# A graph network on one core: edge stages written out, picked groups placed by a list

## The chip, the cores and the metric

The kernel runs on one core of a Trainium2 chip. The metric is the time of one execution on the device, in microseconds (us). Five engines work side by side, each with its own stream of instructions: TensorE (PE), VectorE (DVE), ScalarE (ACT), GpSimd (POOL) and SyncE (SP). They meet only at semaphores.

## The reference

There are 3125 nodes with 128 features each and 53125 edges (25000 drawn ones in both directions and 3125 loops), sorted by their target. Three layers gather over the edges. Cut to what matters:

```python
# first layer: weighted sums over the edges, then a linear map
out = x + segment_sum(norm * x[src], dst) + segment_sum(norm * x[dst], src)
x = x + relu(out @ W.T + b)
# two further layers, each:
h = layer_norm(x)
m = einsum(concat(h[dst], h[src]), W_pre) + b_pre
aggs = concat(mean(m), min(m), max(m), std(m))      # per dst
x = x + (concat(h, aggs, aggs*amp, aggs*att) @ W_post + b_post) @ W_lin + b_lin
x = x + gelu(layer_norm(x) @ W1 + b1) @ W2 + b2
```

In the kernel the per-target part of each message is added after the aggregation, so that an edge stage needs for each edge one row of a table in DRAM, the row of its source node.

## The kernel before, in words

Each of the three layers has an edge stage (`q` = 0, 1, 2). The edges lie as 128 partitions by K = 416 columns; four columns are a group (`G` = 4), so a stage has 104 groups. The work of a stage, for each group:

- **POOL** (L510 to L525) fetches the rows: one indirect DMA for each column, 128 rows of 512 bytes, into one of `RING` = 8 slots of the tile `rows`. It may reuse a slot when the group that was in it has been scanned (stage 0) or lifted (stages 1 and 2).
- **ACT**, in stages 1 and 2 only, lifts a group (L704 to L716): three instructions write its negative, a copy and its square to one of two PSUM buffers. Group n may be lifted when group n-2 has been scanned.
- **DVE** scans (`scan_phase`, L1250 to L1286): a running minimum, maximum, sum and sum of squares along the columns, which restarts where the target changes. That is one instruction a column in stage 0 and two in stages 1 and 2 (L1272 and L1278, half of the state each).
- **SP** stores the state of each scanned group to DRAM (L478 to L491), 256 KB a group in stage 0 and 1 MB in the others; there are `R` = 4 state slots.

One group in eight, the last of each turn (`PICK` = 7), isn't fetched but picked by PE. The table lies in SBUF as well, split into three bf16 parts (`split_table`). For each of its 25 blocks of 128 nodes a match matrix of 128x512 says which of the group's 512 sources is which node of the block, and PE multiplies it with the block: 12 matmuls a block (4 columns by 3 parts), all summed in the PSUM bank `ps_c` (`pull`, L888 to L908). Of the 25 match matrices DVE makes 19, one instruction each (L1247, 3 slots), placed one after each column from column 4 of a turn on (`AFTER_V`), and ACT makes 6, two instructions each (L641 and L644, 2 slots). Both compare against the picked group's sources, which SP loads to `spread` by a broadcast DMA and ACT copies to PSUM (L634). So a stage has 13 turns of 8 groups, 91 fetched groups and 13 picked ones; the turns are hardware loops (`Fori`) on SP, ACT, PE and DVE, and written out on POOL.

After a stage a short chain follows: the last states cross the partitions, one row for each partition is mended in DRAM, and POOL fetches the state at each node's last edge for the dense part of the layer. The next stage's first fetch waits for the last store of its table.

Of the kernel before, what the change touches and what calls it, by code (L numbers as in the profile page):

```python
# [35 lines left out]
P = 128  # L36
# [8 lines left out]
TURNS = K // (G * RING)  # L45
# [12 lines left out]
assert K == ITERS * G * R and K == TURNS * G * RING and RING % R == 0 and NB % U == 0  # L58
# [47 lines left out]
def graph_layers(nc, x, src, dst, W, b0, ln1_g, ln1_b, W_pre, b_pre, W_post, b_post, W_lin, b_lin,  # L106
                 ln2_g, ln2_b, W1, b1, W2, b2, out):
    with ExitStack() as ctx:
# [8 lines left out]
        picks = nc.dram_tensor("picks", ((TURNS + 1) * G, P), F16).ap()  # L117
# [71 lines left out]
        rows = sb("rows", [P, RING, G, D])  # L189
# [11 lines left out]
        spread = sb("spread", [P, G * P], F16)  # L201
# [13 lines left out]
        nst = rows[:].rearrange("p r g f -> p r (g f)")  # L215
# [37 lines left out]
        pulled_to = ps_c.rearrange("p (j f) -> p j f", j=G)  # L253
# [39 lines left out]
        gathered = [sem(f"gathered{g}") for g in range(RING)]  # L293
# [13 lines left out]
        spread_in = sem("spread_in")  # L307
# [84 lines left out]

        def per_step(q):
            return 1 if q == 0 else 2
# [20 lines left out]
        def _(sp):  # L415
# [25 lines left out]

            sp.wait_ge(blank, 2)
# [4 lines left out]
            for q in range(PHASES):  # L447
# [19 lines left out]
                if q == 0:  # L467
                    sp.wait_ge(picks_a, 1)
                    sp.dma_start(picks[0:TURNS * G], scaled[0:TURNS * G, 0].bitcast(F16)[:, 0:P]
                                 ).then_inc(picks_st, 16)  # L470
                    sp.dma_start(picks[TURNS * G:], scaled[0:G, 0].bitcast(F16)[:, 0:P]
                                 ).then_inc(picks_st, 16)
                    sp.wait_ge(picks_st, 32)
                    turns_of = picks.rearrange("(i j) p -> i (j p)", j=G)
                    sp.dma_start(spread[:], turns_of[0:1].to_broadcast([P, G * P])
                                 ).then_inc(spread_in, 16)
                view = states[q][0:P * K].rearrange("(p k) f -> p k f", k=K)
                inc = G * per_step(q)  # L478
                with sp.Fori(0, TURNS) as i:
                    for s in range(RING):  # L480
                        g = s % R
                        sp.wait_ge(scanned, i * (RING * inc) + (scanned_before(q) + (s + 1) * inc))
                        piece = state[:, g, :, 2 * D:3 * D] if q == 0 else state[:, g]
                        sp.dma_start(view[:, bass.ds(i * (RING * G) + s * G, G), :], piece
                                     ).then_inc(stored[g], 16)
                        if s == PICK - 1:
                            sp.wait_ge(matched_a, i * len(PICK_A) + (q * TURNS + 1) * len(PICK_A))
                            sp.dma_start(spread[:], turns_of[bass.ds(i + 1, 1)].to_broadcast(
                                [P, G * P])).then_inc(spread_in, 16)
# [7 lines left out]
        def _(pool):  # L497
# [11 lines left out]
            for q in range(PHASES):  # L509
# [6 lines left out]
                for n in range(GROUPS):  # L516
                    if n % RING == PICK:
                        continue
                    if n >= RING and q == 0:
                        pool.wait_ge(scanned, (n - RING + 1) * G)  # L520
                    elif n >= RING:
                        pool.wait_ge(lifted, (q - 1) * GROUPS + n - RING + 1)
                    for j in range(G):
                        k = n * G + j
                        pool.indirect_dma_start(  # L525
                            rows[:, n % RING, j], None, table[q],
                            bass.IndirectOffsetOnAxis(ap=src_i[:, k:k + 1], axis=0)
                        ).then_inc(gathered[n % RING], 16)
# [26 lines left out]
        def _(act):  # L555
# [39 lines left out]
            for l in range(LAYERS):  # L595
# [4 lines left out]
                for j in range(DM // P):  # L600
# [8 lines left out]
            nc.scalar.copy(scaled[0:TURNS * G, 0].bitcast(F16)[:, 0:P], ps_o[0][0:TURNS * G, 0:P]  # L609
                           ).then_inc(picks_a, 1)  # L610
# [19 lines left out]
            def spread_turn(q, i):  # L630

                act.wait_ge(matched_v, i * len(PICK_V) + (q * TURNS * len(PICK_V) + 1))
                act.wait_ge(spread_in, i * 16 + 16 * (q * TURNS + 1))
                nc.scalar.copy(ps_s[:, 0:G * P // 2], spread[:].bitcast(F32)).then_inc(spread_a, 1)  # L634

            def match(q, i, u):

                b = PICK_A[u]
                turn = i * len(PICK_A) + q * TURNS * len(PICK_A)
                act.wait_ge(used_a, turn + (u + SLOTS_A - 1))  # L640
                nc.scalar.activation(turned[:, u % 2], spread[:], ACT.Square,  # L641
                                     bias=node_h[:, b:b + 1]).then_inc(square_a, 1)
                act.wait_ge(square_a, turn + (u + 1))
                nc.scalar.activation(match_a[:, u % SLOTS_A], turned[:, u % 2], ACT.Relu,  # L644
# [21 lines left out]
            with act.Fori(0, TURNS) as i:  # L666
                spread_turn(0, i)
                for u in range(len(PICK_A)):
                    match(0, i, u)
# [30 lines left out]
            for l in range(LAYERS):  # L700
# [3 lines left out]
                with act.Fori(0, TURNS) as i:  # L704
                    for g in range(RING):
# [333 lines left out]
        def _(dve):  # L1039
# [14 lines left out]
            def after(ins):  # L1054
                return mark(ins)
# [481 lines left out]
```

## Time and profile before

| | us |
|---|---|
| median of 3 runs (1864.81 to 1867.97) | 1867.06 |
| the profiled execution's own time | 1871.99 |
| its span in the profile | 1870.2 |
| PE busy, 13511 matmuls | 1114.0 |
| DVE busy, 3957 instructions | 1376.1 |
| ACT busy, 1654 instructions | 907.5 |
| POOL busy, 1184 instructions | 1136.8 |

Times within the profile count from the start of the span. Busy time is the time in which an engine had an instruction under way; instructions of DVE and ACT overlap by part of their length, so that start times, not durations, give the pace. The words after an idle time name what ended it. "Issue" is time in which nothing was waited for that the profile shows.

### The profile page before, as it was taken

The page shows a single profiled execution, that of the slowest core. Times are in us where ns is not written, and L with a number is a line of the kernel's source. Part 1 is how long each engine was busy: PE and PEld are TensorE (multiplying, and loading weights), DVE is VectorE, ACT ScalarE, POOL GpSimd, SP SyncE. Part 2 cuts the span into 40 slices and gives each one's busy share as a digit, 9 for nine tenths or more (in the row PEclk, how much of TensorE's full clock was granted, in tenths as well). Part 3 has the DMA queues.
Part 4 walks back from the last instruction along what each step waited for, and adds up shares of the span by engine and source line. Part 5 has one row for each costly group of instructions (what it writes and reads, how often), then busy time and mean ns, then how long its engine had stood idle before and what let it go on. Part 6 is the DMA issues. An engine that isn't in the chain of part 4 may idle for free.

```text
span 1870.2 us, 43308 instructions
## 1 busy us (share of the span) xinstructions
PE 1114.0 (60%) x13511; PEld 973.0 (52%) x13511; DVE 1376.1 (74%) x3957; ACT 907.5 (49%) x1654; POOL 1136.8 (61%) x1184
## 2 busy tenths in 40 slices
PE   3376556556555456557556558945664655664688
PEld 1365555556423346546546447634654654654576
DVE  7465544554446799999989937869999999997472
ACT  5332122132133566556556537435655656654563
POOL 1777777777650777777777541037777777774400
PEclk8588778788756778878878859977887887887699
DMA  4454444444411587887888741027778778777401
GB/s 125 110 138 115 116 116 118 116 117 115 110 40 50 186 321 293 297 301 294 296 298 297 287 140 45 13 70 255 287 290 310 288 287 312 287 291 270 124 24 36
DMA packets 157479, 354.54 MB, mean 190 GB/s; under 512 B 32380, under 2 KB 105981, under 8 KB 130799
## 3 DMA queue, kind: packets, MB, share of 16 engines
q1 hardware_dynamic: 113695, 265.93, 38.5%
q0 software_dynamic: 40128, 87.57, 18.1%
q10 hardware_dynamic: 3600, 0.40, 0.2%
q8 instruction: 22, 0.36, 0.1%
q14 instruction: 34, 0.28, 0.0%
HBM read 101.26 MB, written 252.53 MB: 189 GB/s over the span
## 4 chain that ended last, share of the span: by engine, by line
POOL 42%; issue 19%; PE 14%; DVE 9%; ACT 7%; DMA 7%; DVEq 1%; ACTq 1%; SPq 0%; POOLq 0%
POOL rows L525 41%; DMA rows<-table,src_i 4%; PE ps L905 3%; PE ps L974 2%; PE ps L963 2%; DVE state L1272 2%; PE ps L1003 2%; PE ps L883 1%; DVE state L1278 1%; PE ps L1013 1%; ACT turned L787 1%; DVE state L1286 1%; DVE match_v L1247 1%; DMA states<-state 1%; PE ps L930 1%
## 5 line engine op out<-in xcount | busy, mean ns | idle before, releaser
L525 POOL DMA_INDIRECT rows<-table,src_i x1092 | 1053.5, 965 | 521.3 <-issue 321.5
L905 PE MATMUL ps<-second,match_v 128*128 128x128 bf16 x8892 | 649.0, 234 | 82.0 <-DVE match_v L1247 80.7
L905 PEld LDWEIGHTS ps<-second,match_v 128*128 128x128 bf16 x8892 | 578.4, 106 | 132.0 <-DVE match_v L1247 117.9
L1272 DVE SCALAR_TENSOR_TENSOR state<-state,lim,ps 128x256 f32<-128x256 f32 x832 | 393.8, 473 | 52.3 <-ACT ps L716 47.3
L1278 DVE SCALAR_TENSOR_TENSOR state<-state,keep,ps 128x256 f32<-128x256 f32 x832 | 394.8, 475 | 0.0
L1247 DVE TENSOR_SCALAR match_v<-ps,node_f 128x512 bf16<-128x512 f16 x741 | 354.5, 478 | 16.4 <-PE ps L905 16.1
L902 PE MATMUL ps<-second,nothing 128*128 128x512 bf16 x39 | 23.7, 608 | 501.9 <-DVE match_v L1247 501.9
L902 PEld LDWEIGHTS ps<-second,nothing 128*128 128x128 bf16 x39 | 4.0, 104 | 515.3 <-DVE match_v L1247 515.3
L1286 DVE SCALAR_TENSOR_TENSOR state<-state,keep,rows 128x128 f32<-128x128 f32 x364 | 126.5, 348 | 183.3 <-DMA rows<-table,src_i 170.3
L641 ACT ACTIVATE turned<-spread,node_h 128x512 f32<-128x512 f16 x234 | 166.9, 713 | 174.6 <-PE ps L905 172.1
L714 ACT ACTIVATE ps<-rows 128x512 f32<-128x512 f32 x182 | 108.0, 594 | 220.1 <-DMA rows<-table,src_i 134.8
L905 PE MATMUL ps<-second,match_a 128*128 128x128 bf16 x2808 | 206.3, 226 | 0.0
L905 PEld LDWEIGHTS ps<-second,match_a 128*128 128x128 bf16 x2808 | 177.9, 102 | 0.0
L644 ACT ACTIVATE match_a<-turned,ones 128x512 bf16<-128x512 f32 x234 | 168.9, 722 | 7.6
L548 POOL DMA_INDIRECT rows<-states,end_i x75 | 73.2, 977 | 70.3 <-DVE state L1411 40.2
L634 ACT COPY ps<-spread 128x256 f32<-128x256 f32 x39 | 14.2, 363 | 193.3 <-DMA spread<-picks 193.2
L716 ACT ACTIVATE ps<-rows 128x512 f32<-128x512 f32 x182 | 107.7, 592 | 0.0
L715 ACT COPY ps<-rows 128x512 f32<-128x512 f32 x182 | 103.8, 570 | 0.0
L1003 PE MATMUL ps<-wt,turned 128*128 128x96 f32 x400 | 65.2, 314 | 13.6 <-ACT turned L787 9.9
L1003 PEld LDWEIGHTS ps<-wt,turned 128*128 128x128 f32 x400 | 56.6, 219 | 24.4 <-ACT turned L787 24.4
L760 ACT ACTIVATE state<-ps,b1c 128x512 f32<-128x512 f32 (+1 forms) x56 | 35.3, 641 | 56.3 <-PE ps L963 55.3
L1013 PE MATMUL ps<-ident,state 128*128 128x128 f32 x200 | 36.0, 310 | 37.1 <-ACT state L739 37.1
(242 smaller groups left out, 1105.3 us busy)
## 6 DMA issues: line engine op xcount, KB each, us to landing
states<-state SPq DMA_DIRECT2D x208, 1024.0 KB
states<-state SPq DMA_DIRECT2D x104, 256.0 KB
rows<-table,src_i POOLq DMA_INDIRECT x1092
spread<-picks SPq DMA_DIRECT2D x40, 128.0 KB, 5.3
table<-second SPq DMA_DIRECT2D x12, 256.0 KB, 2.3
table<-own SPq DMA_DIRECT2D x5, 320.0 KB, 3.5
out<-cur SPq DMA_DIRECT2D x6, 256.0 KB, 2.3
rows<-states,end_i POOLq DMA_INDIRECT x75, 3.6
```

What stands on the lines that cost most here:

```text
L525: pool.indirect_dma_start(rows[:, n % RING, j], None, table[q], bass.IndirectOffsetOnAxis(ap=src_i[:, k:k + 1], axis=0)).then_inc(gathered ...
L641: nc.scalar.activation(turned[:, u % 2], spread[:], ACT.Square, bias=node_h[:, b:b + 1]).then_inc(square_a, 1)
L644: nc.scalar.activation(match_a[:, u % SLOTS_A], turned[:, u % 2], ACT.Relu, bias=ones[:, 0:1], scale=-1.0).then_inc(matched_a, 1)
L714: nc.scalar.mul(lift[g % 2][:, 0], source, -1.0)
L715: nc.scalar.copy(lift[g % 2][:, 1], source)
L716: nc.scalar.square(lift[g % 2][:, 2], source).then_inc(lifted, 1)
L905: last = nc.tensor.matmul(pulled_to[:, j], chosen[:, j * P:(j + 1) * P], split[:, b, c], start=False, stop=False)
L1003: last = nc.tensor.matmul(ps_m[n % 2][:, t * 3 * FIN:(t + 1) * 3 * FIN], turned[:, n % 3, t * P:(t + 1) * P], wt[:, l, t], start=True, sto ...
L1247: nc.vector.tensor_scalar(match_v[:, t % SLOTS_V], spread_p, node_f[:, b:b + 1], None, ALU.is_equal).then_inc(matched_v, 1)
L1272: nc.vector.scalar_tensor_tensor(out=state[:, g, j, 0:2 * D].rearrange("p (a f) -> p a f", a=2), in0=state[:, pg, pj, 0:2 * D].rearrange(" ...
L1278: nc.vector.scalar_tensor_tensor(out=state[:, g, j, 2 * D:4 * D].rearrange("p (a f) -> p a f", a=2), in0=state[:, pg, pj, 2 * D:4 * D].rea ...
L1286: nc.vector.scalar_tensor_tensor(out=state[:, g, j, 2 * D:3 * D], in0=state[:, pg, pj, 2 * D:3 * D], scalar=keep[:, bass.ds(k, 1)], in1=pu ...
```

## The change

The turns are gone: all three edge stages are written out group by group on DVE, ACT and SP, with constants in place of loop registers. Which groups are picked follows from a list:

- Stage 0 picks 19 groups, every fifth, the last of the stage among them (13, 18, ..., 103). Stages 1 and 2 pick 16, every sixth (13, 19, ..., 103). Before, each stage picked 13.
- In stage 0 the picked groups rotate over three PSUM banks (`ps_c` and both of `ps_o`); in the others there is `ps_c` alone. PE's `pull` keeps a loop, over three picks in stage 0 and one in the others.
- ACT makes 8 of the 25 match matrices and DVE 17; both have 4 slots. `spread` has two buffers.
- DVE's matches for a pick begin 10 groups ahead of it in stage 0, and 6 groups and two columns ahead in stages 1 and 2, one after each column. ACT's stand behind the lifts of the groups 6 to 2 ahead of the picked one: two, two, two, one and one.
- `rows` has 11 slots, and only fetched groups take one.
- The list of picked sources needs a second piece (DVE, one more PE transpose and ACT copy, and another store), since stages 0 and 1 pick different groups.

The core of the diff:

```diff
-PICK = RING - 1
-PICK_A = [3, 6, 10, 14, 18, 22]
+EVERY = (5, 6, 6)
+PICKS = (19, 16, 16)
+PICK_A = [2, 5, 8, 11, 14, 17, 20, 23]
-SLOTS_V, SLOTS_A = 3, 2
-AFTER_V = {4 + t: t for t in range(len(PICK_V))}
-AFTER_A = {1: [0, 1], 2: [2], 3: [3], 4: [4], 5: [5]}
+SLOTS_V, SLOTS_A = 4, 4
+SLOTS = 11
+HANDED = (10, 6)
...
+        def pick_at(q, n):
+            p, left = divmod(n - (GROUPS - 1 - (PICKS[q] - 1) * EVERY[q]), EVERY[q])
+            return p if 0 <= p < PICKS[q] and left == 0 else None
...
 # POOL
-                for n in range(GROUPS):
-                    if n % RING == PICK:
-                        continue
-                    if n >= RING and q == 0:
-                        pool.wait_ge(scanned, (n - RING + 1) * G)
+                for m, n in enumerate(fetched[q]):
+                    slot, _ = fetch_of(q, n)
+                    if m >= SLOTS and q == 0:
+                        pool.wait_ge(scanned, (fetched[q][m - SLOTS] + 1) * G)
...
 # ACT, stages 1 and 2
-                with act.Fori(0, TURNS) as i:
-                    for g in range(RING):
+                for n in range(GROUPS):
...
+                    if (p := pick_at(q, n + 1 + HANDED[1])) is not None:
+                        spread_turn(picks_before(q) + p)
+                    for d, some in enumerate(([0, 1], [2, 3], [4, 5], [6], [7])):
+                        if (p := pick_at(q, n - d + HANDED[1])) is not None:
+                            for u in some:
+                                match(picks_before(q) + p, u)
...
 # PE, pull
+                if q == 0:
+                    pe.wait_ge(scanned, i * (step * EVERY[0] * G) + (p * EVERY[0] + 1) * G)
+                else:
+                    pe.wait_ge(lifted, i * (step * EVERY[q]) + (
+                        (q - 1) * GROUPS + picked_group(q, p) - EVERY[q] + 1))
...
 # DVE
+            def due(q, k):
+                for t in range(NV):
+                    n, left = divmod(k - t + (2 if q else 0), G)
+                    if left == 0 and (p := pick_at(q, n + HANDED[min(q, 1)])) is not None:
+                        return picks_before(q) + p, t
+                return None
...
-                with dve.Fori(0, TURNS) as i:
-                    for s in range(RING):
+                for n in range(GROUPS):
```

## Rows read from the trace of the kernel before

**Rows 1.** Windows of the three edge stages: busy us (count), PEclk, DMA share, GB/s.
```profile
79.00:509.00 430.00, 262.17 (x3926) 249.60 (x3926) 224.91 (x652) 112.06 (x164) 323.16 (x341) 0.82 0.46 118
604.00:1076.00 472.00, 270.95 (x3927) 245.87 (x3928) 433.88 (x1084) 282.12 (x483) 349.38 (x364) 0.79 0.79 286
1246.00:1720.00 474.00, 270.04 (x3926) 244.76 (x3926) 435.49 (x1087) 282.29 (x483) 351.97 (x364) 0.79 0.78 285
```

**Rows 2.** Chain that ended last, whole span, shares by line.
```profile
by line: POOL rows L525 41.2%; issue 18.9%; DMA rows<-table,src_i 4.3%; PE ps L905 3.3%; PE ps L974 2.5%; PE ps L963 2.3%; DVE state L1272 2.2%; PE ps L1003 1.9%; PE ps L883 1.4%; DVE state L1278 1.3%; PE ps L1013 1.1%; ACT turned L787 1.0%
```

**Rows 3.** Timeline of POOL: first and last fetch of each stage (start, length, instruction).
```profile
44.10 1.11 POOL L525 DMA_INDIRECT rows<-table,src_i  x1 [39.26 <-DMA table<-own]
...
504.82 0.94 POOL L525 DMA_INDIRECT rows<-table,src_i  x1 [0.30 <-issue]
...
603.89 1.15 POOL L525 DMA_INDIRECT rows<-table,src_i  x1 [45.47 <-DMA table<-second]
...
813.35 0.94 POOL L525 DMA_INDIRECT rows<-table,src_i  x1 [0.30 <-issue]
...
1063.05 0.94 POOL L525 DMA_INDIRECT rows<-table,src_i  x1 [0.30 <-issue]
...
1244.97 4.78 POOL L525 DMA_INDIRECT rows<-table,src_i  x1 [104.65 <-DMA table<-second]
...
1707.66 0.94 POOL L525 DMA_INDIRECT rows<-table,src_i  x1 [0.30 <-issue]
```

**Rows 4.** Timeline of DVE: end of stage 0, and stage 1.
```profile
510.11 1.79 DVE L1286 SCALAR_TENSOR_TENSOR state<-state,keep,ps 128x128 f32<-128x128 f32 x4
...
804.81 0.47 DVE L1272 SCALAR_TENSOR_TENSOR state<-state,lim,ps 128x256 f32<-128x256 f32 x1
...
805.59 0.48 DVE L1247 TENSOR_SCALAR match_v<-ps,node_f 128x512 bf16<-128x512 f16 x1
...
830.26 0.48 DVE L1278 SCALAR_TENSOR_TENSOR state<-state,keep,ps 128x256 f32<-128x256 f32 x1
830.87 0.48 DVE L1272 SCALAR_TENSOR_TENSOR state<-state,lim,ps 128x256 f32<-128x256 f32 x1
...
1046.37 0.48 DVE L1272 SCALAR_TENSOR_TENSOR state<-state,lim,ps 128x256 f32<-128x256 f32 x1 [2.14 <-ACT ps L716]
...
1075.36 0.48 DVE L1278 SCALAR_TENSOR_TENSOR state<-state,keep,ps 128x256 f32<-128x256 f32 x1
```

**Rows 5.** Waits of DVE in stage 1, then stage 2: total us, times, longest.
```profile
DVE state L1272 <- ACT ps L716: 20.9, 18, 2.5
...
DVE state L1272 <- ACT ps L716: 26.4, 21, 2.5
```

**Rows 6.** Chain that ended last, in order of time: a late landing before group 97.
```profile
1038.08 6.32 DMA rows<-table,src_i
```

**Rows 7.** Timeline of ACT in stage 1: a match, a lift, and a lift waiting for rows.
```profile
802.65 0.71 ACT L641 ACTIVATE turned<-spread,node_h 128x512 f32<-128x512 f16 x1
...
804.02 0.58 ACT L714 ACTIVATE ps<-rows 128x512 f32<-128x512 f32 x1
...
805.05 0.59 ACT L716 ACTIVATE ps<-rows 128x512 f32<-128x512 f32 x1
...
816.05 0.60 ACT L714 ACTIVATE ps<-rows 128x512 f32<-128x512 f32 x1 [1.60 <-DMA rows<-table,src_i]
```

**Rows 8.** Timeline of PE: one picked group of stage 0, from start to end.
```profile
105.41 0.61 PE L902 MATMUL ps<-second,nothing 128*128 128x512 bf16 x1 [5.83 <-DVE match_v L1247]
105.81 3.83 PE L905 MATMUL ps<-second,match_v 128*128 128x128 bf16 x36
...
112.16 2.17 PE L905 MATMUL ps<-second,match_v 128*128 128x128 bf16 x36
...
124.22 0.38 PE L908 MATMUL ps<-second,nothing 128*128 128x512 bf16 x1
```

**Rows 9.** Windows of PE alone, 4 to 8 us after a picked group's end: PEclk, DMA, GB/s.
```profile
828.00:832.00 4.00, 0.00 (x0) 0.69 0.95 334
```

More of the change, by code:

```diff
@@ L44 @@
 RING = 8
-TURNS = K // (G * RING)
 GROUPS = K // G
@@ L468, in _ @@
                     sp.wait_ge(picks_a, 1)
[L469 to L472, printed above, removed]
+                    for h in range(2):
+                        w = PICKS[h] * G
+                        sp.dma_start(picks[h * PICKS[0] * G:h * PICKS[0] * G + w],
+                                     scaled[0:w, h].bitcast(F16)[:, 0:P]).then_inc(picks_st, 16)
@@ L608, in _ @@
             act.wait_ge(picks_t, 1)
-            nc.scalar.copy(scaled[0:TURNS * G, 0].bitcast(F16)[:, 0:P], ps_o[0][0:TURNS * G, 0:P]
-                           ).then_inc(picks_a, 1)
+            for h in range(2):
+                w = PICKS[h] * G
+                last = nc.scalar.copy(scaled[0:w, h].bitcast(F16)[:, 0:P],
+                                      ps_o[0][0:w, h * P:(h + 1) * P])
+            last.then_inc(picks_a, 1)
             act.wait_ge(small_in, n_small)
@@ L665, in _ @@
             split_table(0)
[L666 to L669 removed]
+            act.wait_ge(codes, 1)
+            for p in range(PICKS[0]):
+                spread_turn(p)
+                for u in range(NA):
+                    match(p, u)
             for s in range(NQ + 4):
@@ L910, in _ @@
-            pull(0)
+                whole = to.rearrange("p j f -> p (j f)")
+                if q == 0:
+                    pe.wait_ge(scanned, i * (step * EVERY[0] * G) + (p * EVERY[0] + 1) * G)
+                else:
+                    pe.wait_ge(lifted, i * (step * EVERY[q]) + (
+                        (q - 1) * GROUPS + picked_group(q, p) - EVERY[q] + 1))
+                for b in range(NB):
+                    if b in PICK_A:
+                        u = PICK_A.index(b)
+                        pe.wait_ge(matched_a, i * (step * NA) + (c * NA + u + 1))
+                        chosen, used = match_a[:, u % SLOTS_A], used_a
+                    else:
+                        u = PICK_V.index(b)
+                        pe.wait_ge(matched_v, i * (step * NV) + (c * NV + u + 1))
+                        chosen, used = match_v[:, u % SLOTS_V], used_v
+                    if b == 0:
+                        nc.tensor.matmul(whole, nothing[:], some, start=True, stop=False)
+                    for j in range(G):
+                        for c3 in range(3):
+                            last = nc.tensor.matmul(to[:, j], chosen[:, j * P:(j + 1) * P],
+                                                    split[:, b, c3], start=False, stop=False)
+                    last.then_inc(used, 1)
@@ new lines, in pull, with pull_stage @@
+                nc.tensor.matmul(whole, nothing[:], some, start=False, stop=True).then_inc(pulled, 1)
+            def pull_stage(q):
+                step = len(pulled_to[q])
+                with pe.Fori(0, PICKS[q] // step) as i:
+                    for p in range(step):
+                        pull(q, i, step, p, pulled_to[q][p])
+                for p in range(PICKS[q] - PICKS[q] % step, PICKS[q]):
+                    pull(q, 0, step, p, pulled_to[q][p % step])
+            pe.wait_ge(fold_tc, 2)
```

255 lines of the change are left out of this document (132 added, 123 removed).

## The prediction, made before the changed kernel was seen

> **What bounds the kernel now.** I read the chain that ended last first. POOL's row fetches hold 41% of it and "issue" another 19% [rows 2]; these belong together, since each fetch is 0.94 us long and 0.30 us of "issue" stands before it [rows 3]. So most of the time is a line of fetches that follow each other without a wait. The timeline of POOL gives its pace: 364 fetches a stage, the first at 44.10 and the last at 504.82 in stage 0, 603.89 to 1063.05 in stage 1, 1244.97 to 1707.66 in stage 2 [rows 3]. Undisturbed, one takes 0.94 + 0.31 = 1.248 us (the starts of sixteen neighbours in a row lie so far apart), and 363 steps make 453.2 us; what is left over, 7.5, 6.0 and 9.5 us, are a few long ones near a stage's start.
>
> Next the windows by stage. In stage 0 DVE is busy for 225 of 430 us and ACT for 112: POOL alone sets the time. In stages 1 and 2 DVE is busy for 434 of 472 and 435 of 474 us [rows 1]. The timeline of DVE says why: the step from one instruction to the next is 0.39 us, for scan and match alike (two steps from 804.81 to 805.59), and from 1046.37 to 1075.36 stand 56 scan instructions and 19 matches without a gap, 74 steps of 0.392 us [rows 4]. A stage has 832 + 13 x 19 = 1079 of them, 423 us. It runs from 626.76 to 1075.84, 449 us, and waits for lifted rows for 20.9 us in it, 26.4 in stage 2 [rows 5]. So in stages 1 and 2 POOL is the limit (28 fetches in eight groups, 34.9 us) and DVE is 2.4 us a turn behind it (83 steps, 32.5 us). That small distance decides what the change is worth there.
>
> **Stage 0.** 19 picks in place of 13 take away 6 groups, 24 fetches of 1.248 us: 30.0 us. What must hide: a period is now five groups with 16 fetches, 20.0 us.
> - DVE: 19 x 17 = 323 matches against 247, 76 more at 0.39, makes 225 + 30 = 255 us in some 400. Hidden.
> - ACT: a match is 1.37 us (802.65 to 804.02, its two instructions) [rows 7]; eight and the copy of the sources are 11.3 us of 20. Hidden.
> - PE: a picked group in which it hardly waited lasted from 105.41 to 124.60, 19.2 us: the first three blocks at 1.22 us each after 5.8 us of idleness, the others at 0.67 us (36 matmuls in 2.0 us) [rows 8]. Without the slow start it is 17.6 us. So PE needs 17.6 to 19.2 us of every 20.0, the narrowest cover in this stage. What helps is the lead: the matches begin ten groups ahead and end six groups ahead of their use, and three banks let PE start before the last pick has been scanned. Even at 20.5 us a pick it would be 19 x 0.5 = 10 us late at the end, out of some 20 us of lead. I price PE at nothing; if the cover is gone it is the first rival.
> - SP gets one more kind of wait between its stores, for ACT's matches of the pick before. Those are done two groups or more earlier, so the state stores behind it in SP's queue are not held. Two source buffers in place of one take away ACT's wait for the load, which cost nothing.
> - Head of the stage: six more small DVE instructions (about 1.2 us), a transpose, a copy of 0.26 us and a store. DVE then waits 15 us for ACT, and ACT for its loads; the first fetch doesn't wait for any of them. Nothing, at most 1.5 us.
> - Eleven slots: POOL hardly waited on eight. Nothing.
> The last fetched group is again the one before the last, so the tail (504.82 to 511.9) [rows 3, 4] stays. Stage 0: -30.0 us, bounds -15 and -31.
>
> **Stages 1 and 2.** Three more picks take away 12 fetches, 15.0 us of POOL's line. But DVE gets 16 x 17 = 272 matches for 247: 1104 steps, 432.8 us. In a period of six groups DVE needs 48 + 17 = 65 steps, 25.5 us, and POOL 20 fetches, 25.0 us. DVE is now the limit, by half a microsecond, and the gain is cut to what its waits were.
>
> The first pick is group 13, so groups 0 to 12 are all fetched, at 5.0 us each, while DVE scans one in 3.1 us: it must wait until group 12. That group's last fetch is the 52nd, at 603.9 + 51 x 1.248 + 6.0 = 673.5. From a fetch's start to the scan I have two rows: 813.35 to 816.05 and then a lift of 1.6 us, 4.3 us in all; and 1038.08 to 1046.37, 8.3 us, behind a stretch in which stores of 1 MB crowd the DMA engines [rows 3, 4, 6, 7]. DVE so begins group 12 at 677.8 or 681.8. Behind it stand 736 scan instructions and 255 matches, 991 steps, 388.5 us: the end is at 1066.3 or 1070.3, against 1075.84. Stage 1 gains 9.5 or 5.5. In stage 2 the 52nd fetch starts at 1245.0 + 63.6 + 9.5 = 1318.1, the end is at 1710.9 or 1714.9 against 1720.23: 9.3 or 5.3. The landing before group 12 is of the short kind (fetches set the pace, few stores), but in the first periods POOL has no lead yet (it grows by 0.5 us a period), and a late landing can cost a wait again. I take 6.5 each, 13.0 for both. POOL's own end, 15 us earlier, leaves group 102 ready at about 1056, 7 us before it is used.
>
> What must hide here:
> - ACT: a lift is 1.6 us and two matches 2.7 us [rows 7], together 4.4 us in a group of 4.7 us (12 steps). In all 128 matches for 78, 50 x 1.37 = 69 us more than the 282 busy now [rows 1], 351 of some 440. It fits, with 0.3 us to spare in the groups with two matches; the four slots take away its waits for PE.
> - PE: 25 blocks by 17 columns of 1.18 us, 0.80 us a block against 0.67 at full clock. Five columns, 3.9 us, lie between the last match and the lift that needs the result; the last block and the closing matmul take 1.1 us of these.
> - The turn's end: DVE shows 0.61 in place of 0.39 us at a loop's return (830.26 to 830.87) [rows 4], 12 x 0.2 = 2.6 us a stage; written out it goes. I leave it inside the range.
> A rule speaks to the loops. The row above shows 0.2 us for DVE's return. The Trainium skill (Runtime: NRT & Kernel Launch, Instruction fetch mechanics) says that a taken branch to a target outside the small instruction window forces a fetch before execution goes on, while straight code is fetched ahead. By that rule the written-out DVE and ACT streams lose nothing, and PE's body of three picks in stage 0 may stall six times at its return; such a stall would fall on the slack above, so the sum stays and PE's rival becomes a little likelier.
>
> **The sum.** 30.0 + 6.5 + 6.5 = 43.0 us. On the profiled execution's own time it is 1871.99 - 43.0 = 1829.0; the median shown is 4.9 us below that execution, so 1867.06 - 43.0 = 1824 us. Bounds of the parts: gain of 15 + 5.3 + 5.5 = 26 (1841) to 31 + 12 + 12 = 55 (1812).
>
> **The rivals.**
> - PE's clock. The granted clock is 0.79 to 0.82 over a stage [rows 1], and 0.69 four to eight microseconds after a pick [rows 9]; it is at its lower level, 1.2 GHz, when a pick begins and at 2.4 GHz from the fourth block on. For it: PE has 10% or less to spare in stage 0. Against it: the gaps between picks shrink from about 12 us to 2 to 5. It decides from about 0.9 us a block on in stages 1 and 2. At 1.22 us throughout a pick would take 31.3 us: 19 x 31.3 + 82 ends stage 0 at 677 in place of 512, and 16 x 31.3 each stage of the others 80 us later: 2190 us.
> - Late hand-over in stages 1 and 2, the one that ends on the other side. Each pick is handed over in the order match, pull, lift, scan, and ACT has 0.3 us to spare where it makes two matches. If DVE waits w us at each of the 32 picks, the gain is 43 - 32w; it is gone at w = 1.3, and at 2.5 us, the longest wait that DVE has now [rows 5], the time is 1867 - 43 + 80 = 1904. For it: one bank, so PE can't start the next pick before the last is lifted. Against it: the previous pick is lifted while DVE is two columns from the next first match.
> - No gain in stages 1 and 2: DVE's 25 added matches (10 us) and its waits stay as they are. Then 1837.
> - All goes well: short landings, no turn ends, and stage 1 and 2 gain 10 to 12 each: 1812.
>
> **How the numbers follow.** My forecast (1817 to 1833) has 0.62; nothing gained in stages 1 and 2 (1833 to 1845) 0.13; the better case (1807 to 1817) 0.09; a hand-over that is late by 0.6 to 1.2 us a pick (1845 to 1863) 0.07; within 0.2% of 1867, which is about what a measurement of this kernel can tell from no change, 0.03; later still, or the clock, 0.06. Faster is 0.91, same 0.03, slower 0.06. The range from 1811 to 1847 leaves out less than 0.2.
>
> **What would show it.** Stage 0: 340 fetches still 1.248 us apart, the last near 475, and DVE ending near 482. Stages 1 and 2: 352 fetches, the last 15 us earlier than now counted from the first, DVE with hardly a wait from group 13 on and 0.392 us a step, its end 439 to 444 us after its start. PE: a pick lasts 17 to 20 us in stage 0, at a higher granted clock than 0.8. It is wrong if POOL waits for scanned or lifted groups, if DVE's matches wait for PE, if DVE waits for ACT at each picked group, or if a step of DVE is longer than 0.392 us in the written-out code.

## The result, and the profile after

The changed kernel takes 1810.47 us (median of 4 runs, 1809.18 to 1811.8) against 1866.05 us for the one before on the same chip: a ratio of 0.9701, interval 0.9685 to 0.9718. The gain is 55.6 us where 43.0 was forecast, and 1810.5 lies just under the range given (1811 to 1847). The direction and the mechanism held; the size was short by a quarter, mostly because two terms were too small: the gain of stages 1 and 2, and the stretches around the stages, which were put at nothing.

The page of the changed kernel: its span, its busy times, and the shares of the chain that ended last.

```profile
span 1807.4 us, 45047 instructions
PE 1261.3 (70%) x17047; PEld 1166.5 (65%) x17136; DVE 1418.4 (78%) x4089; ACT 1136.2 (63%) x2015; POOL 1086.1 (60%) x1136
DVE 44%; POOL 18%; PE 15%; issue 10%; ACT 6%; DMA 5%; ACTq 0%; DVEq 0%; POOLq 0%; another core or an unknown queue 0%
```

The chain has changed hands: the fetches held 41% of it and "issue" 19 [rows 2], now VectorE holds 44%.

The three edge stages in windows (busy us and count of PE, PE weight loads, DVE, ACT, POOL; then PEclk, DMA share, GB/s), to be read against [rows 1]:

```profile
43.00:482.00 439.00, 342.60 (x5724) 335.67 (x5749) 265.19 (x757) 219.04 (x331) 327.63 (x340) 0.90 0.47 126
570.00:1033.00 463.00, 306.66 (x4803) 299.90 (x4835) 442.12 (x1110) 348.93 (x586) 337.47 (x352) 0.84 0.80 292
1197.00:1660.00 463.00, 308.38 (x4804) 303.28 (x4836) 446.38 (x1118) 349.23 (x586) 337.69 (x352) 0.83 0.80 291
```

There are 340 and twice 352 fetches, PE is busier in all three, and its granted clock rose from 0.82 to 0.90 in stage 0.

POOL's timeline, first and last fetch of each stage, answers [rows 3]:

```profile
43.60 1.11 POOL L554 DMA_INDIRECT rows<-table,src_i  x1 [38.77 <-DMA table<-own]
...
473.60 0.94 POOL L554 DMA_INDIRECT rows<-table,src_i  x1 [0.30 <-issue]
...
570.00 1.41 POOL L554 DMA_INDIRECT rows<-table,src_i  x1 [44.62 <-DMA table<-second]
...
1013.50 0.94 POOL L554 DMA_INDIRECT rows<-table,src_i  x1 [0.30 <-issue]
...
1197.35 1.39 POOL L554 DMA_INDIRECT rows<-table,src_i  x1 [102.78 <-DMA table<-second]
...
1641.09 0.94 POOL L554 DMA_INDIRECT rows<-table,src_i  x1 [0.31 <-issue]
```

VectorE's timeline: the two last groups of stage 0 (four columns each), the last two times it waits for lifted rows in stage 1, and that stage's last scan, to be read against [rows 4, 5].

```profile
476.10 1.51 DVE L1355 SCALAR_TENSOR_TENSOR state<-state,keep,rows 128x128 f32<-128x128 f32 x4 [3.42 <-DMA rows<-table,src_i]
477.74 1.50 DVE L1355 SCALAR_TENSOR_TENSOR state<-state,keep,ps 128x128 f32<-128x128 f32 x4
...
630.93 0.48 DVE L1341 SCALAR_TENSOR_TENSOR state<-state,lim,ps 128x256 f32<-128x256 f32 x1 [1.24 <-ACT ps L752]
...
644.04 0.48 DVE L1341 SCALAR_TENSOR_TENSOR state<-state,lim,ps 128x256 f32<-128x256 f32 x1 [0.85 <-ACT ps L752]
...
1031.99 0.47 DVE L1347 SCALAR_TENSOR_TENSOR state<-state,keep,ps 128x256 f32<-128x256 f32 x1
```

From 644.04 to 1032.46 VectorE doesn't wait once: 388.4 us for the 991 steps that the prediction counted behind group 12, 0.392 us each. The last fetch starts 19.0 us before the last scan's end where it was 12.8 before: POOL now runs ahead.

Cutting the span at each stage's first fetch and last scan gives, in us (the two traces of before and of after are of separate executions, the second pair taken for the experiments below):

| | before | before, second | after | after, second |
|---|---|---|---|---|
| head | 44.1 | 43.9 | 43.6 | 43.9 |
| stage 0 | 467.8 | 468.7 | 435.6 | 436.4 |
| between 0 and 1 | 92.0 | 91.7 | 90.8 | 89.4 |
| stage 1 | 472.0 | 471.6 | 462.5 | 462.8 |
| between 1 and 2 | 169.1 | 169.0 | 164.9 | 166.5 |
| stage 2 | 475.3 | 472.0 | 461.9 | 461.6 |
| behind 2 | 150.0 | 150.6 | 148.2 | 148.7 |

Stage 0 gave 32.2 us, stage 1 9.2, stage 2 11.9 (means of the two traces each), and the stretches around them, whose code no edit touches, some 7. These add up to 60, not to the 55.6 of the medians: the traced executions lie 62.8 and 58.1 us apart. So the parts say where the gain lies, and their sum is some 5 us more than a usual execution gains.

### The profile page after: what moved, and what is told of

Read it like the earlier page. It is cut to its first block, busy times and chain, and to the rows that moved or that the text cites. A ratio compares the mean times of both kernels' runs of the same rounds, so it can differ in the third digit from the quotient of the medians.

```text
span 1807.4 us, 45047 instructions
## 1 busy us (share of the span) xinstructions
PE 1261.3 (70%) x17047; PEld 1166.5 (65%) x17136; DVE 1418.4 (78%) x4089; ACT 1136.2 (63%) x2015; POOL 1086.1 (60%) x1136
## 4 chain that ended last, share of the span: by engine, by line
DVE 44%; POOL 18%; PE 15%; issue 10%; ACT 6%; DMA 5%; ACTq 0%; DVEq 0%; POOLq 0%; another core or an unknown queue 0%
POOL rows L554 17%; DVE state L1341 15%; DVE state L1347 13%; DVE match_v L1306 12%; PE ps L951 5%; DMA rows<-table,src_i 3%; PE ps L1029 3%; PE ps L1018 2%; PE ps L1058 2%; PE ps L923 1%; DVE state L1355 1%; PE ps L1068 1%; ACT turned L825 1%; PE ps L985 1%; ACT second L766 1%
## 5 line engine op out<-in xcount | busy, mean ns | idle before, releaser
L554 POOL DMA_INDIRECT rows<-table,src_i x1044 | 1002.8, 961 | 503.4 <-issue 304.2
L951 PE MATMUL ps<-second,match_v 128*128 128x128 bf16 x10404 | 723.4, 229 | 338.8 <-DVE match_v L1306 259.0
L951 PEld LDWEIGHTS ps<-second,match_v 128*128 128x128 bf16 x10404 | 656.7, 103 | 45.8 <-DVE match_v L1306 32.4
L1306 DVE TENSOR_SCALAR match_v<-ps,node_f 128x512 bf16<-128x512 f16 x867 | 413.2, 477 | 46.3 <-PE ps L951 45.7
L951 PE MATMUL ps<-second,match_a 128*128 128x128 bf16 x4896 | 358.9, 226 | 6.7 <-ACT match_a L679 6.7
L679 ACT ACTIVATE match_a<-turned,ones 128x512 bf16<-128x512 f32 x408 | 294.5, 722 | 55.8 <-PE ps L951 43.0
L951 PEld LDWEIGHTS ps<-second,match_a 128*128 128x128 bf16 x4896 | 308.8, 102 | 7.8 <-ACT match_a L679 7.7
L674 ACT ACTIVATE turned<-spread,node_h 128x512 f32<-128x512 f16 x408 | 289.1, 709 | 0.0
L1355 DVE SCALAR_TENSOR_TENSOR state<-state,keep,rows 128x128 f32<-128x128 f32 x340 | 117.8, 347 | 100.0 <-DMA rows<-table,src_i 97.3
L1018 PE MATMUL ps<-scratch,w 128*128 128x512 f32 (+1 forms) x112 | 49.2, 559 | 5.7 <-ACT scratch L787 2.6
```

The lines of the kernel that those rows point to most:

```text
L554: pool.indirect_dma_start(rows[:, slot, j], None, table[q], bass.IndirectOffsetOnAxis(ap=src_i[:, k:k + 1], axis=0)).then_inc(gathered[slo ...
L674: nc.scalar.activation(turned[:, m % 2], spread[:, c % 2], ACT.Square, bias=node_h[:, b:b + 1]).then_inc(square_a, 1)
L679: nc.scalar.activation(match_a[:, m % SLOTS_A], turned[:, m % 2], ACT.Relu, bias=ones[:, 0:1], scale=-1.0).then_inc(matched_a, 1)
L951: last = nc.tensor.matmul(to[:, j], chosen[:, j * P:(j + 1) * P], split[:, b, c3], start=False, stop=False)
L1306: nc.vector.tensor_scalar(match_v[:, t % SLOTS_V], spread_p, node_f[:, b:b + 1], None, ALU.is_equal).then_inc(matched_v, 1)
L1355: nc.vector.scalar_tensor_tensor(out=state[:, g, j, 2 * D:3 * D], in0=state[:, pg, pj, 2 * D:3 * D], scalar=keep[:, k:k + 1], in1=source[: ...
```

## The experiments

Each kernel ran beside the one before; ratios are to that one on its own chip.

**Is the stretch between the stages the change's?** `before_again` is the kernel before, unedited.

> The kernel before once more, for a second trace. The profiled execution of before lasted 1871.99 us, 6 us over the median of its timed runs. Theory A: the parts that no edit touches (head, the stretches between the stages, tail; together 7.8 us shorter in the trace of after) are as short in this second trace as in after, within 2 us, and its stage 2 begins with a first fetch of about 1.4 us, not 4.8. Rival B: the change shortens these parts (by what it leaves in the queues or buffers); then this trace shows them as long as the first one did: 92.0 us between stages 0 and 1, 169.1 between 1 and 2, 150.0 at the end.

Its first fetches of stage 2 (timeline of POOL), and the end of its stage 1 in the chain of waits:

```profile
1244.86 1.06 POOL L525 DMA_INDIRECT rows<-table,src_i  x1 [104.33 <-DMA table<-second]
1246.22 1.10 POOL L525 DMA_INDIRECT rows<-table,src_i  x1 [0.30 <-issue]
```

```profile
1076.04 5.57 DMA states<-state
...
1082.39 0.94 POOL fixrow L533
```

Both were half right. The 4.8 us first fetch [rows 3] belonged to one execution: it made stage 2 3.3 us longer there. The head and the stretches repeat within 0.6 us here; how far they repeat in the written-out kernels is told under `after_again`. The second fence says where to look: after the last scan the last state store takes 5.6 us to land, and the mending fetch waits for it. In the changed kernel's chain it is this:

```profile
1032.49 3.83 DMA states<-state
...
1037.09 0.94 POOL fixrow L562
```

**The form without the picks.** `all_eight` keeps everything of the change but picks one group in eight.

```diff
-EVERY = (5, 6, 6)
-PICKS = (19, 16, 16)
+EVERY = (8, 8, 8)
+PICKS = (13, 13, 13)
-HANDED = (10, 6)
+HANDED = (6, 6)
-                    p = pick_at(q, n + (8 if q == 0 else 6))
+                    p = pick_at(q, n + 6)
```

(PE's wait for the previous lift is one group later too, here and in the next.)

> The written-out kernel with its rings, three banks and 8 blocks on ScalarE, but with one group in eight picked in all three stages, 13 each, as before. Theory A (the gain is fetches taken from GpSimd, and in stages 1 and 2 what VectorE lets through): 91 fetched groups a stage as before, GpSimd sets the pace again, the time is that of before less 0 to 4 us (1862 to 1866), and VectorE waits for lifted rows more than before, since it has 26 matches fewer a stage. Rival B (writing out and deeper rings bring a part by themselves): 1850 or less.

1855.3 against 1869.3 us, ratio 0.9928 (0.9911 to 0.9944): 14 us from everything in the change but the added picks: the written-out form, the rings, the banks, the split of the matrices and the order of the loads. I had expected 0 to 4. Theory A falls in part: the picks account for some 42 of the 55.6 us, not all of it. VectorE does wait more, as expected (waits of DVE in stages 1 and 2 together: us, times, longest; 47.3 us before [rows 5]), since the fetches set the pace again:

```profile
DVE state L1341 <- ACT ps L752: 62.7, 69, 2.9
```

**Stage 0 alone.** `stage0_only` has 19 picks in stage 0 and 13 in the others.

```diff
-EVERY = (5, 6, 6)
-PICKS = (19, 16, 16)
+EVERY = (5, 8, 8)
+PICKS = (19, 13, 13)
```

> The changed kernel with 19 picks in stage 0, but 13 picks (one in eight) in stages 1 and 2. Theory A: stage 0 is worth 32 us and stages 1 and 2 together about 19, so this runs at 1830 to 1834, and its stage 0 is the changed kernel's. Rival B (stage 0's gain is partly given back behind it, or stages 1 and 2 gain from something else than the picks): under 1825 or over 1840.

1827.2 us, ratio 0.9773 (0.9757 to 0.9789), 3 us under theory A's window. Stage 0 lasts 436.7 us, as in the changed kernel; stages 1 and 2 last 470.2 and 470.8. So the additional picks of stage 0 are worth 28 us (1855.3 to 1827.2), and those of stages 1 and 2 together 16.6 by the stages' lengths, 7.6 and 9.0 us (some 13 by the ratios).

**Is VectorE the limit of stages 1 and 2?** `vector_19` gives two of ScalarE's eight matrices back to it.

```diff
-PICK_A = [2, 5, 8, 11, 14, 17, 20, 23]
-SLOTS_V, SLOTS_A = 4, 4
+PICK_A = [3, 6, 10, 14, 18, 22]
+SLOTS_V, SLOTS_A = 4, 3
...
-                    for d, some in enumerate(([0, 1], [2, 3], [4, 5], [6], [7])):
+                    for d, some in enumerate(([0, 1], [2], [3], [4], [5])):
```

> The changed kernel with 19 of the 25 match matrices on VectorE and 6 on ScalarE (3 slots there, since the count must divide), as before; picks stay 19, 16, 16. Theory A (VectorE sets the pace of stages 1 and 2 from the first pick on): 32 more VectorE steps of 0.392 us in each, 12.5 us a stage, 25 in all, stage 0 unchanged: 1835. Rival B (ScalarE or the fetches set the pace): VectorE takes it in its waits, 1811 to 1818. Rival C (PE behind the matches): no change either.

1836.0 us, ratio 0.9824 (0.9808 to 0.9841): theory A. Stage 0 is 437.2 us, stages 1 and 2 are 475.4 and 474.7, longer by 12.9 and 12.8 us where 32 steps of 0.392 make 12.5. Behind group 12 VectorE again doesn't wait: 30 of the 32 steps lie there and take 11.5 and 11.7 us, the rest is a start of group 12 that is 1.1 to 1.3 us later. The fetches end as early as in the changed kernel; the last scan is 31.5 and 30.9 us behind them. (Six matrices need 3 slots in place of 4 on ScalarE; `match_slots_3_2` below shows what fewer slots can cost.)

**Less on VectorE.** `scalar_9` goes the other way.

```diff
-PICK_A = [2, 5, 8, 11, 14, 17, 20, 23]
-SLOTS_V, SLOTS_A = 4, 4
+PICK_A = [2, 5, 8, 11, 14, 17, 19, 21, 23]
+SLOTS_V, SLOTS_A = 4, 3
...
-                    for d, some in enumerate(([0, 1], [2, 3], [4, 5], [6], [7])):
+                    for d, some in enumerate(([0], [1, 2], [3, 4], [5, 6], [7], [8]), -1):
```

> The changed kernel with 9 of the 25 match matrices on ScalarE (3 slots, the first made one group earlier) and 16 on VectorE. Theory A (VectorE is the limit from the first pick on, with GpSimd close behind): 16 steps of 0.392 us fewer, 6.3 us a stage in stages 1 and 2, of which GpSimd's line of fetches lets through 4 to 6; stage 0 unchanged: 1798 to 1803. Rival B (ScalarE at nine matches hands the lifts over late): 1810 or more, with VectorE waiting for lifts behind ScalarE.

1800.1 us (1798.7 to 1802.1), ratio 0.9632 (0.9613 to 0.9652): faster than both kernels, than the changed one by 10 us by the lengths of stages 1 and 2 and by 13 by the ratios. Its windows of stages 1 and 2:

```profile
573.00:1032.00 459.00, 304.92 (x4801) 302.23 (x4834) 435.89 (x1095) 367.30 (x618) 338.35 (x352) 0.84 0.82 294
1197.00:1653.00 456.00, 304.53 (x4802) 300.14 (x4835) 439.54 (x1101) 369.12 (x618) 337.79 (x352) 0.85 0.82 296
```

They last 458.5 and 455.8 us, 4.1 and 5.9 shorter, in the 4 to 6 that the fetches let through. VectorE still doesn't wait once behind group 12, so it is still the limit. But the last scan is now 14.2 and 11.7 us behind the last fetch, and where the fetches set the pace (`stage0_only`) it is 11.3 and 12.0 behind. By this a tenth matrix on ScalarE could bring 3 us in stage 1 and nothing in stage 2; that is an estimate, no run has it.

**What the form brings: SyncE's loop.** `store_written` is the kernel before with `with sp.Fori(0, TURNS) as i:` replaced by `for i in range(TURNS):`.

> The kernel before with only SyncE's three turn loops written out, so that the stores of states and the loads of sources have constant addresses; all else is before. In the four written-out kernels traced so far the time from the last scan to the mending fetch is 3.1, 4.6 and 4.8 us in the three stages, in both traces of before 4.2, 6.4 and 6.2. Theory A (a store with an address from a loop register lands later): these three waits shrink by 1 to 1.8 us each and the time by 4 to 6 us, 0.2 to 0.35%. Rival B (the late landing comes from traffic or from another engine's loop): no change within 1.5 us, and the three waits stay.

Ratio 0.9995 (0.9982 to 1.0007), and the waits are 3.7, 6.0 and 6.0 us: at most 0.5 us less each than the means of before. Theory A, my explanation of the late landing by an address from a register, falls.

**VectorE's loop.** `vector_written` does the same on VectorE alone.

> The kernel before with only VectorE's three turn loops written out (constant waits and scalars). Theory A (VectorE's dependent step in stage 0 is longer in the loop because its wait is against a register: 0.48 us in both traces of before, 0.38 in the written-out kernels): the step falls to 0.38, the last scan of stage 0 ends 1.4 us sooner after the last fetch, stages 1 and 2 end up to 2 us sooner, 3 to 5 us in all, and the wait for the last store stays at 4.2, 6.4 and 6.2 us. Rival B (the step is shorter because of something else in the change): nothing.

Ratio 0.9988 (0.9975 to 1.0), which is hardly to be told from nothing. Its trace tells more. The last group of stage 0 in VectorE's timeline:

```profile
508.51 1.50 DVE L1286 SCALAR_TENSOR_TENSOR state<-state,keep,ps 128x128 f32<-128x128 f32 x4
```

Four dependent columns take 1.50 us where they took 1.79 [rows 4]; the stage ends 0.8 to 1.0 us sooner after its last fetch (6.3 for 7.1 and 7.3), 0.6 of it by the shorter steps of the two last groups. The waits for the last store are 4.6, 6.4 and 6.2 us, as before. So a part of theory A is shown, the shorter step, and its worth by the ratio is 2 us (0 to 5).

The shorter step is not all that moved the end of stage 0. From the start of the last fetch to the scan of its group pass 3.3 and 3.6 us in the traces of before, and 2.5 in the changed kernel's. Before, SyncE's store of the previous group goes out with that fetch (504.82); in the changed kernel it goes 0.9 us ahead of it (473.60). VectorE in before, then SyncE in before and after:

```profile
508.17 1.80 DVE L1286 SCALAR_TENSOR_TENSOR state<-state,keep,rows 128x128 f32<-128x128 f32 x4 [3.29 <-DMA rows<-table,src_i]
...
505.03 0.37 SPq L484 DMA_DIRECT2D states<-state  x1
...
472.70 0.36 SPq L514 DMA_DIRECT2D states<-state  x1
```

All traces fall in line. In the six in which that store goes out 0.1 to 0.5 us behind the last fetch (both of before, the three with loops of before written out, and `two_banks`) the scan comes 3.1 to 3.6 us after the fetch. In the other ten the store goes 0.7 to 0.9 us ahead of the fetch, and it takes 2.5 to 2.7. In before, VectorE makes matches between the scans of the previous group, until 504.13, which makes its store late; in the changed kernel they are done groups earlier. No run moved this store alone, so the store as the cause is not shown.

**All three loops.** `all_written` writes out SyncE's, ScalarE's and VectorE's turns of the kernel before and changes nothing else.

> The kernel before with the turn loops of SyncE, ScalarE and VectorE all written out, with its picks, rings, slots and the order of loads and stores as they were. Theory A (the parts add up: VectorE's own 2 to 4 us, SyncE's nothing, ScalarE's nothing, and the load ahead of the last store stays where it was): 1862 to 1867 where before is 1869, and the time from the last scan to the mending fetch stays at 4, 6 and 6 us. Rival B (the loops together cost what was missing): 8 to 14 us less than before.

Ratio 0.9972 (0.9958 to 0.9985), 1861.8 against 1867.6 us. The parts add up to 5 us, and the waits for the last store are 4.3, 5.8 and 5.6 us. Theory A's side, at its low end; the 14 us of `all_eight` are not the loops alone.

**The load ahead of the last store.** In each turn the loop of before loaded the next turn's sources between the stores of the seventh and the eighth group, in the last turn as well. The changed kernel loads them 8 or 6 groups before a stage's end. `late_load` puts that load back to just ahead of the last store.

```diff
-                    elif p is not None and q + 1 < PHASES:
+                    if n == GROUPS - 2 and q + 1 < PHASES:
                         load_spread(q + 1, 0)
```

> The changed kernel with the first load of sources for the next stage (128 KB, SyncE's queue) moved from 8 or 6 groups before a stage's end to just ahead of its last state store, where the loop of before had such a load in every turn, the last one too. Theory A (the load ahead of the last store is what makes that store land later in before): the time from the last scan to the mending fetch rises from 3.1 to about 4.2 us after stage 0 and from 4.6 to about 6.2 after stage 1, and stays at 4.6 to 5.0 after stage 2, which has no such load; the time rises by 2 to 3 us. Rival B (the order of the queue doesn't matter, the landing is later because of loop registers in several engines together): all three stay.

Theory A. Time from the last scan to the mending fetch, in us:

| | stage 0 | stage 1 | stage 2 |
|---|---|---|---|
| before (two traces) | 4.3, 4.1 | 6.3, 6.5 | 5.8, 6.5 |
| after (two traces) | 3.1, 3.1 | 4.6, 4.6 | 5.0, 4.6 |
| late_load | 4.4 | 5.7 | 4.9 |

The chain of `late_load` at the end of stage 1:

```profile
1037.33 4.94 DMA states<-state
...
1043.03 0.94 POOL fixrow L562
```

3.83 us became 4.94, and only where the load was moved. The whole ratio is 0.9716 (0.9689 to 0.9743): 2.8 us over the changed kernel's, as large as expected, but the intervals overlap, so the time alone shows nothing. That the load makes the last store land later is shown for stages 0 and 1 by this and by `store_written`, which kept the load and the waits: it is all of the difference in stage 0 (1.3 us) and 1.1 of the 1.8 us in stage 1. Behind stage 2, where the loop of before had the load and the changed kernel has none, the 1.3 us are not tested.

**PE's loop.** `pe_written` writes out PE's picks.

> The changed kernel with PE's picks written out too. In its trace PE starts the first block of every third pick of stage 0 some 2.5 us after the matrix is there (138.3 to 140.8). Theory A (that is the loop's return, hidden by the lead of the picks): the delay goes, VectorE waits for PE less than 45.7 us in stage 0, and the time stays within 2 us of 1810. Rival B (it reaches the path, or written-out matmuls stall at fetches): more than 3 us either way.

In the changed kernel's stage 0, PE's timeline has this (its last matrix of one round of three picks, and the first of the next):

```profile
136.89 0.83 PE L951 MATMUL ps<-second,match_v 128*128 128x128 bf16 x12
140.78 2.52 PE L951 MATMUL ps<-second,match_v 128*128 128x128 bf16 x24 [3.06 <-DVE match_v L1306]
```

and VectorE's has the match that it is said to wait for, done at 138.3:

```profile
137.83 0.48 DVE L1306 TENSOR_SCALAR match_v<-ps,node_f 128x512 bf16<-128x512 f16 x1 [0.28 <-PE ps L951]
```

Written out, VectorE's waits for PE in stage 0 fall from 45.7 to 15.7 us. The Trainium skill (Runtime: NRT & Kernel Launch, Instruction fetch mechanics) says that a taken branch to a target outside the instruction window forces a fetch; the 2.5 us at the loop's return, and their going, agree with it, though no row shows the fetch itself. The time is 1814.5 us, over the window of theory A, but before took 1868.6 on this chip, and the ratio is 0.971 (0.9691 to 0.973) against 0.9701: the delay was hidden, and nothing is won.

**The rings.** Three kernels take back one depth each. `two_banks`:

```diff
-                     for some in ([ps_c, *ps_o], [ps_c], [ps_c])]
+                     for some in ([ps_c, ps_o[0]], [ps_c], [ps_c])]
...
-                    pe.wait_ge(scanned, i * (step * EVERY[0] * G) + (p * EVERY[0] + 1) * G)
+                    pe.wait_ge(scanned, i * (step * EVERY[0] * G) + (p * EVERY[0] + 4) * G)
```

> The changed kernel with two PSUM banks for the picks of stage 0 in place of three, PE waiting for three groups more to be scanned before it starts one. Theory A (the picks have some 20 us of lead, and in steady state 17.8 us of work in 20): stage 0 stays within 1.5 us of 435.6, time 1809 to 1813. Rival B (the third bank is what gives PE its room): PE starts each pick later, falls behind, and stage 0 gets 5 us or more longer.

Ratio 0.9701 (0.968 to 0.9723): theory A in time. Stage 0 is 437.4 us, 0.3 over the bound of theory A and far from rival B; with three banks it took 435.5 to 437.8 in the kernels with 19 picks. But the lead is used up. In its stage 0 the waits of VectorE are these:

```profile
DVE match_v L1306 <- PE ps L951: 136.7, 164, 2.1
DVE state L1355 <- DMA rows<-table,src_i: 2.6, 1, 2.6
```

against 45.7 us and 97.3 in the changed kernel. It has hardly ever to wait for rows, since PE holds it back behind the fetches all along. The third bank isn't needed for the time; whether a twentieth pick would need it, no run shows.

`slots_8` has `SLOTS = 8`.

> The changed kernel with 8 slots for fetched rows in place of 11. Theory A (depth of this ring isn't what bound before): GpSimd waits for a slot only late in stages 1 and 2, where it has run ahead of VectorE by up to 8 us or two groups; time within 3 us of 1810. Rival B (the ring matters): stages 1 and 2 lengthen by 3 us or more each.

Ratio 0.9696 (0.9671 to 0.9722): no difference; stages 463.1 and 461.9 us. GpSimd never waits for a slot: no idle time before a fetch is longer than the usual 0.3 us once a stage is under way.

`match_slots_3_2` has `SLOTS_V, SLOTS_A = 3, 2`.

> The changed kernel with 3 slots for VectorE's match matrices and 2 for ScalarE's, as before, in place of 4 and 4. Theory A (in stages 1 and 2 ScalarE makes two matrices behind one lift and has 0.3 us to spare there; with two slots it waits for PE with the next lift behind it in its stream): VectorE waits for lifts in every period, stages 1 and 2 lengthen by 1 us or more a pick, 15 to 50 us in all. Rival B (the slots matter only to PE, which has time): within 3 us of 1810.

Ratio 0.9731 (0.9709 to 0.9753): 0.3% over the changed kernel's, with overlapping intervals. My theory A was wrong: stages 1 and 2 lengthen by 2.6 and 2.7 us, not by 15 or more. In stage 1 ScalarE waits for PE 30 times, and for 1.1 us at most:

```profile
ACT match_a L679 <- PE ps L951: 21.7, 30, 1.1
```

These waits fall where the lift isn't due yet: VectorE waits for lifts 8.1 us in that stage, against 7.6. Most of the 2.6 us lies behind group 12 (389.9 us from there to the last scan's start against 388.0), where VectorE's own matches now wait for PE, 0.7 us in stage 1 and 1.7 in stage 2 (stage 1 shown); the rest is not assigned:

```profile
DVE match_v L1306 <- PE ps L951: 0.7, 4, 0.2
```

**The changed kernel again.** `after_again` is its second trace.

> The changed kernel once more. Theory A (trace scatter): its three edge stages repeat within 1 us of the first trace (435.6, 462.5, 461.9), while the stretch between stages 0 and 1 (90.8 in the first trace) may differ by 2 us; ratio to before 0.970 again. Rival B: the stretches repeat closely too, and their difference to before (92.0, 169.1, 150.0 against 90.8, 164.9, 148.2) is all the change's.

1813.0 against 1867.6 us, ratio 0.9711 (0.9692 to 0.9729). The edge stages repeat within 0.8 us; the stretches differ by 1.4, 1.6 and 0.5 us. All sixteen traces say more about the stretches: five are of the kernel before or of it with loops written out, eleven of the changed form (us):

| | five of before | eleven of the changed form | means differ by |
|---|---|---|---|
| between 0 and 1 | 90.8 to 92.0 | 88.5 to 94.2 | 0.5 |
| between 1 and 2 | 167.5 to 170.8 | 164.9 to 167.2 | 3.4 |
| behind 2 | 149.6 to 150.6 | 147.7 to 148.9 | 1.7 |

The first can't be told from scatter. The other two, 5 us together, belong to the change. So theory A holds for one stretch and rival B for two.

## Why the forecast was right in kind and short in size

The step that failed is the sizing of two terms. The gain of stages 1 and 2 was put at 6.5 us each and measured 9.2 and 11.9, since VectorE began group 12 after a short landing, and the stretches around the stages were put at nothing and gave 5 to 7. The measured time ended 0.5 us under the range; the median of before alone moved by 1.0 us (1867.06 to 1866.05) with one more run, so the half microsecond itself says little.

- **Stage 0, forecast -30.0, measured -32.2 us.** The term of the fetches held: 340 of them, 1.248 us apart, and first to last fetch is 30.7 us shorter. The step "the tail stays" failed: it went from 7.1 and 7.3 to 5.6 us. Of this 0.6 us is VectorE's dependent column, 0.38 us in written-out code and 0.48 in the loop; `vector_written` shows it by itself. The prediction named the turn's return as the only cost of the loop on VectorE. The other 0.8 to 1.0 us is the last fetch, scanned 2.5 us after its start in place of 3.3 and 3.6; that goes with the place of the previous group's store, and its cause stays open.
- **PE as the narrow cover of stage 0.** Right: where PE hardly waits a pick takes 17.8 us (101.28 to 119.07 from one to the next, granted clock 1.00), and the lead absorbs what the loop's return costs. One sign that the prediction had named for being wrong did appear, without cost: VectorE's matches wait for PE in stage 0, 45.7 us in 53 waits (16.1 in 32 before). The clock rival went the other way: the granted clock rose.
- **Stages 1 and 2, forecast -6.5 each, measured -9.2 and -11.9 us.** The mechanism was right in each part: VectorE waits until group 12 and not after, the 991 steps take 388 us, the fetches end first; `vector_19` and `scalar_9` confirm VectorE as the limit from both sides. The mis-sized term is the start of group 12. I had two landings, 4.3 and 8.3 us from fetch to scan, wrote that the short one applied, and then took a gain nearer to that of the long one (6.5 between 5.4 and 9.4) for fear of waits in the first periods. Measured, the last fetch of group 12 stood at 638.96 and the scan at 644.04, 5.1 us (4.4 in stage 2), and no wait came after. With the short landing alone the sum was 9.5 and 9.3. The rest of stage 2 is the 4.8 us first fetch of the one trace that I worked from, which made the forecast start of group 12 late.
- **Around the stages, forecast nothing, measured about -7 us in the two pairs of traces, -5.6 over all sixteen.** This step was missing. I looked at what SyncE's new wait might hold up and not at where its load had stood: between the two last stores of each stage. Moving it ahead by several groups makes the last store land 1.3 and 1.1 us sooner in stages 0 and 1 (`late_load`); 1.3 us more behind stage 2 fit the same cause and are not tested. What is left I could not assign, nor the rest of `all_eight`'s 14 us, which is 5 to 7 (5 are the loops, 2 to 4 the load).
- **Rivals.** Late hand-over did not occur: not one wait behind group 12, although ScalarE makes two matrices behind a lift. The better case, at 1812 and 0.09, was what came, and of its reasons the short landings came true. (Its turn ends were no further gain: the sum of 991 steps of 0.392 us already left them out.) That the total fell beside it is in part luck: stage 1 gave less than its 10 to 12, and the stretches, which it put at nothing, gave 5 to 7.

## What to carry to other kernels

When a change takes work off one engine's line, count the steps of the engine next behind it: here 991 steps by 0.392 us from the short landing gave the new length of stage 1 to a microsecond, and said that one more matrix moved to ScalarE would pay (1800 us). Where two measured values bound a term and the row nearest in kind picks one, take that one and leave the fear to the range; the fear wasn't empty, as from the last fetch of group 12 to its scan passed 4.2 to 6.8 us over the kernels with 16 picks. Look at what stands in a DMA queue just ahead of a transfer that others wait for: a load of 128 KB ahead of the last store cost over a microsecond at the ends of stages 0 and 1.

## What was not expected of the hardware

A chain of dependent VectorE instructions of 128 columns steps at 0.48 us in the hardware loop, where the wait's value and the scalar's address come from registers, and at 0.38 us written out (1.79 and 1.50 us for four); which of the two registers makes it, no run shows. Scans and matches that alternate step at 0.392 us in either form. PE needs 2.5 us at the return of a loop of three picks, 138.3 to 140.8, before it starts on a matrix that is ready.

What the prediction called a few long fetches near a stage's start has a pattern. Two fetches in each stage take 3.1 to 4.3 us in place of 0.94, and each runs beside one of VectorE's two subtractions of 128x3200 that split the table (before, stage 1, POOL and then VectorE):

```profile
616.59 4.04 POOL L525 DMA_INDIRECT rows<-table,src_i  x1 [0.30 <-issue]
623.43 3.62 POOL L525 DMA_INDIRECT rows<-table,src_i  x1 [0.30 <-issue]
...
616.32 3.49 DVE L1235 TENSOR_TENSOR scratch<-scratch,second 128x3200 f32<-128x3200 f32 x1 [11.30 <-ACT second L626]
622.74 3.49 DVE L1237 TENSOR_TENSOR second<-scratch,second 128x3200 bf16<-128x3200 f32 x1 [2.92 <-ACT second L628]
```

The fetch ends at 620.63, VectorE at 619.81. In all sixteen traces, 96 such fetches, whenever the fetch began, it ended 0.81 or 0.82 us behind VectorE's instruction. So the fetch is tied to the end of that instruction; no run here takes apart by what. The two make up 5.8 of the 6.0 us that the prediction found left over in stage 1. The 4.8 us first fetch of stage 2 ended 0.82 us behind a row of seven additions of 128x512 (L1386), but in `before_again` the same additions ran beside a first fetch of 1.06 us that was not held.
